# Edge encoder, attention scores and result store of a four-layer graph network: new one-hot layout, one bias product, scores widened on chip, stores per node group

## The edit

In the encoder the one-hots are laid out class by class, in pairs of lanes, against a table of the cells in which each value stands twice (`spots`). The bias is laid down by one product whose contraction runs over 33 rows, the high part in row 0 and the low part in row 32, in place of two products of one row each. In the attention, the scores no longer go through DRAM: for each group ACT scales the identity by the scores' column, PE multiplies a matrix of ones by it, and DVE copies the outcome to `srel`. DVE's stages in the attention are split and reordered. The result is stored group by group from within the last `spread`, and `store_result` is gone.

```diff
 encode_and_count
-        bias_h, bias_l, ones = p.sb("bias_h", [1, B * D], F32R), p.sb("bias_l", [1, B * D], F32R), p.sb("ones", [1, TILE], F32R)
+        bias_h, bias_hl, ones = p.sb("bias_h", [33, B * D], F32R), p.sb("bias_hl", [33, B * D], F32R), p.sb("ones", [33, TILE], F32R)
-        oh_s, oh_r = ([p.sb(f"{n}{b}", [128, 128, 8], BF16) for b in two] for n in ("oh_s", "oh_r"))
+        spots, lanes = p.sb("spots", [128, W, CELL, 2], BF16), p.sb("lanes", [128, 64, 2], BF16)
+        oh_s, oh_r = ([p.sb(f"{n}{b}", [128, 8, 64, 2], BF16) for b in two] for n in ("oh_s", "oh_r"))
...
-            for b in range(B):
-                sp.dma_start(bias[:, b, :], b_edge.rearrange("(a n) -> a n", a=1)).then_inc(consts, 16)
+            sp.wait_ge(bias_split, 1)
+            for row in (0, 32):
+                for b in range(B):
+                    sp.dma_start(bias[row:row + 1, b, :], b_edge.rearrange("(a n) -> a n", a=1)).then_inc(consts, 16)
...
-                    ins = nc.tensor.matmul(ps_c[:, k // per, (k % per) * R:(k % per + 1) * R], oh_r[b][:, :, k], oh_s[b][:, 0:R, k],
+                    ins = nc.tensor.matmul(ps_c[:, k // per, (k % per) * R:(k % per + 1) * R],
+                                           oh_r[b][:, k, :, :].rearrange("p l t -> p (l t)"),
+                                           oh_s[b][:, k, :, :].rearrange("p l t -> p (l t)")[:, 0:R],
...
-                for part in (bias_l, bias_h):
-                    nc.tensor.matmul(ps_lin[b][0:TILE, :, :].rearrange("p k d -> p (k d)"), ones[:, :], part[:, :],
-                                     start=part is bias_l, stop=False, skip_group_check=True)
+                nc.tensor.matmul(ps_lin[b][0:TILE, :, :].rearrange("p k d -> p (k d)"), ones[:, :], bias_hl[:, :],
+                                 start=True, stop=False, skip_group_check=True)
...
-                    spot = cell[:, bass.ds(n.value, 1), at_k:at_k + COUNT[m]].to_broadcast([128, rows, COUNT[m]])
-                    nc.vector.tensor_tensor(oh[b][:, 0:rows, 0:COUNT[m]], K.number[:, 0:rows, 0:COUNT[m]], spot, ALU.is_equal).then_inc(hot, 1)
+                    spot = spots[:, bass.ds(n.value, 1), at_k:at_k + classes, :].rearrange("p a c t -> p (a c) t")
+                    nc.vector.tensor_tensor(oh[b][:, 0:classes, :, :], lanes[:, :, :].unsqueeze(1).to_broadcast([128, classes, 64, 2]),
+                                            spot.unsqueeze(2).to_broadcast([128, classes, 64, 2]), ALU.is_equal).then_inc(hot, 1)
...
+            nc.vector.tensor_copy(spots[:, :, :, :].rearrange("p w c t -> p (w c) t"),
+                                  cell[:, :, :].rearrange("p w c -> p (w c)").unsqueeze(2).to_broadcast([128, W * CELL, 2])).then_inc(spread, 1)
 spread (the last one gets result=out)
+            def store(c, m, n):
+                at_least(sp, done, c + 1)
+                sp.dma_start(result[bass.ds((c * R).value, R), :], at(out, c.value)).then_inc(stored, 16)
+            pipeline(sp, W, [(3, load), (-1, store)] if result is not None else [(0, load)])
 attend, SP
-            sp.wait_ge(s_out, 1)
-            sp.dma_start(s_dram.rearrange("(w p) -> w p", p=R), s_turned[:, :]).then_inc(s_stored, 16)
-            sp.wait_ge(s_stored, 16)
-            sp.dma_start(srel[:, :], s_dram.partition_broadcast(R)).then_inc(s_in, 16)
 attend, ACT, PE and DVE at the start
+            for s in range(W):
+                if s >= 4:
+                    act.wait_ge(widened, s - 3)
+                nc.scalar.activation(diag[s % 4][:, :], K.ident[0:R, 0:R], ACT.Copy, scale=s_col[:, s:s + 1]).then_inc(diagonal, 1)
+            for j, chunks in BANKS:
+                if j >= 4:
+                    pe.wait_ge(s_in, j - 3)
+                for k, s in enumerate(chunks):
+                    pe.wait_ge(diagonal, s + 1)
+                    nc.tensor.matmul(ps_t[j % 4][0:R, k * R:(k + 1) * R], K.ones[0:R, 0:R], diag[s % 4][:, :], start=k == 0,
+                                     stop=s == chunks[-1], skip_group_check=True).then_inc(widened, 1)
+                nc.vector.tensor_copy(srel[:, chunks[0] * R:(chunks[0] + k) * R], ps_t[j % 4][0:R, 0:k * R]).then_inc(s_in, 1)
 attend, DVE's order
-            pipeline(dve, W, [(1, take_max), (0, weigh), (-2, add)])
+            pipeline(dve, W, [(2, find_members), (1, take_max), (-1, bound), (1, negate), (0, weigh), (-1, invert), (-2, add)])
```

More of the change, by code:

```diff
@@ L790, in encode_and_count @@
     with Part(nc, "encode", ctx) as p:
-        wt, bias = p.sb("wt", [D, D]), p.sb("bias", [1, B, D])
-        bias_h, bias_l, ones = p.sb("bias_h", [1, B * D], F32R), p.sb("bias_l", [1, B * D], F32R), p.sb("ones", [1, TILE], F32R)
+        wt, bias = p.sb("wt", [D, D]), p.sb("bias", [33, B, D])
+        bias_h, bias_hl, ones = p.sb("bias_h", [33, B * D], F32R), p.sb("bias_hl", [33, B * D], F32R), p.sb("ones", [33, TILE], F32R)
         two, four = range(2), range(4)
@@ L811, in encode_and_count @@
                                "rooted", "norm_done", "back", "high_ready", "low_ready"))
-        begun, chain, bias_split, cell_in, hot, counted, taken = (
-            p.sem(n) for n in ("begun", "chain", "bias_split", "cell_in", "hot", "counted", "taken"))
+        begun, chain, bias_split, cell_in, hot, counted, taken, spread = (
+            p.sem(n) for n in ("begun", "chain", "bias_split", "cell_in", "hot", "counted", "taken", "spread"))
         raw_in = [p.sem(f"raw_in{m}") for m in four]
@@ L893, in transpose_back @@
                 ins.then_inc(back, 1)
-            pe.wait_ge(consts, 16 * (B + 1))
-            pe.wait_ge(bias_split, 3)
+            pe.wait_ge(consts, 16 * (2 * B + 1))
+            pe.wait_ge(bias_split, 6)
             pipeline(pe, STEPS, [(1, transpose_in), (0, linear), (-3, transpose_back), (0, count)])
@@ L945, in f @@
                         at_least(dve, counted, c - 1)
-                    oh, rows = ((oh_s, R), (oh_r, 128))[k]
-                    at_k = k * (CLASSES + 1) + FIRST[m]
-                    spot = cell[:, bass.ds(n.value, 1), at_k:at_k + COUNT[m]].to_broadcast([128, rows, COUNT[m]])
-                    nc.vector.tensor_tensor(oh[b][:, 0:rows, 0:COUNT[m]], K.number[:, 0:rows, 0:COUNT[m]], spot, ALU.is_equal).then_inc(hot, 1)
+                    oh, at_k, classes = (oh_s, oh_r)[k], k * (CLASSES + 1) + FIRST[m], COUNT[m]
+                    spot = spots[:, bass.ds(n.value, 1), at_k:at_k + classes, :].rearrange("p a c t -> p (a c) t")
+                    nc.vector.tensor_tensor(oh[b][:, 0:classes, :, :], lanes[:, :, :].unsqueeze(1).to_broadcast([128, classes, 64, 2]),
+                                            spot.unsqueeze(2).to_broadcast([128, classes, 64, 2]), ALU.is_equal).then_inc(hot, 1)
                 return f
@@ L990, in _ @@
             flat = bias[:, :, :].rearrange("p k d -> p (k d)")
-            dve.wait_ge(consts, 16 * (B + 1))
-            nc.vector.tensor_copy(ones[:, :], K.ones[0:1, 0:TILE]).then_inc(bias_split, 1)
+            nc.vector.memset(bias[:, :, :], 0.0).then_inc(bias_split, 1)
+            nc.vector.tensor_copy(ones[:, :], K.ones[0:33, 0:TILE]).then_inc(bias_split, 1)
+            dve.wait_ge(consts, 16 * (2 * B + 1))
             nc.vector.tensor_copy(bias_h[:, :], flat).then_inc(bias_split, 1)
-            dve.wait_ge(bias_split, 2)
-            nc.vector.tensor_tensor(bias_l[:, :], flat, bias_h[:, :].bitcast(F32), ALU.subtract).then_inc(bias_split, 1)
+            dve.wait_ge(bias_split, 3)
+            nc.vector.tensor_copy(bias_hl[:, :], flat).then_inc(bias_split, 1)
+            dve.wait_ge(bias_split, 4)
+            nc.vector.tensor_tensor(bias_hl[32:33, :], flat[32:33, :], bias_h[32:33, :].bitcast(F32), ALU.subtract).then_inc(bias_split, 2)
+            nc.vector.tensor_copy(lanes[:, :, :].rearrange("p l t -> p (l t)"),
+                                  K.number[:, :, 0:1].rearrange("p l a -> p (l a)")).then_inc(spread, 1)
             dve.wait_ge(cell_in, 16)
+            nc.vector.tensor_copy(spots[:, :, :, :].rearrange("p w c t -> p (w c) t"),
+                                  cell[:, :, :].rearrange("p w c -> p (w c)").unsqueeze(2).to_broadcast([128, W * CELL, 2])).then_inc(spread, 1)
+            dve.wait_ge(spread, 2)
             pipeline(dve, STEPS, [(1, one_hots(0)), (0, take_stats), (1, one_hots(1)), (0, take_moments), (-1, normalise(0)),
@@ L1136, in at, with spread @@
     return t[:, bass.ds(w, 1), :].rearrange("p a d -> p (a d)")
-def spread(nc, ctx, K, name, g, bias, out, at_dram, a_dram=None, relu=False, residual=None):
+def spread(nc, ctx, K, name, g, bias, out, at_dram, a_dram=None, relu=False, residual=None, result=None):
     make = a_dram is not None
@@ L1154, in spread @@
             p.sem(n) for n in ("biased", "split", "product", "done", "chain", "added", "turned", "copied"))
-        front_cast, back_cast = p.sem("front_cast"), p.sem("back_cast")
+        stored, front_cast, back_cast = p.sem("stored"), p.sem("front_cast"), p.sem("back_cast")
```

(64 more changed lines are left out.)

## What the kernel has to compute

```python
edge_index = jnp.stack([src, dst])
h = jnp.maximum(_layernorm(x), 0.0)
x = x + two_gcn_convs(h, edge_index)             # layer 0
h = jnp.maximum(_layernorm(x), 0.0)              # layer 1
n = layer_norm(gelu(h @ w_node + b_node))
e = layer_norm(gelu(edge_attr @ w_edge + b_edge))        # the encoder, 50000 rows
for l in range(3):
    m = relu(relu([n[src], n[dst], e] @ msg_w1[l] + msg_b1[l]) @ msg_w2[l] + msg_b2[l])
    n = n + layer_norm([n, segment_sum(m, dst)] @ upd_w[l] + upd_b[l])
x = x + n
h = jnp.maximum(_layernorm(x), 0.0)              # layer 2
gathered = h[src]
scores = gathered @ W[0]                         # one score for each edge, by its sender
w = exp(scores - segment_max(scores, dst)[dst])
x = x + segment_sum((w / segment_sum(w, dst)[dst])[:, None] * gathered, dst)
h = jnp.maximum(_layernorm(x), 0.0)              # layer 3
x = x + two_gcn_convs(h, edge_index)
```

## Where the time went without the edit

| | |
|---|---|
| median of three runs | 3603.8 us |
| profiled execution, its own time | 3606.25 us |
| its span in the trace | 3604.4 us |
| busy share PE, DVE, ACT, POOL | 85%, 67%, 55%, 39% |
| granted TensorE clock, mean | 0.917 |
| DMA, mean over the span | 169 GB/s |

### Profiler output for the unedited kernel

One profiled execution on the slowest core, in us unless ns is written; L12 is line 12 of the kernel. 1 busy time (PEld: TensorE's weight loads), 2 busy tenths in 40 slices (PEclk: granted clock), 3 DMA queues, 4 the chain that ended last, 5 costly groups with the idle time before them and its releaser, 6 DMA issues. The chain is left out here.

```text
span 3604.4 us, 94981 instructions
## 1 busy us (share of the span) xinstructions
PE 3068.8 (85%) x24240; PEld 2831.0 (79%) x24240; DVE 2410.3 (67%) x6853; ACT 1966.9 (55%) x4522; POOL 1391.2 (39%) x1398
## 2 busy tenths in 40 slices
PE   0526999958878999999799999979999997299787
PEld 0324777738775999999599999969999997299677
DVE  4775888856666666666566666656666666699565
ACT  1233555536546666666466666646666663377344
POOL 0001222210004777776277777717777773000000
PEclk9557989969988999999899999999999998599889
DMA  1003666638654777776377777727777772222246
GB/s 29 0 1 117 215 216 215 217 112 296 221 173 137 214 215 212 216 215 191 98 214 214 214 215 213 215 74 217 214 214 215 214 214 76 81 90 71 95 172 209
DMA packets 462665, 608.49 MB, mean 169 GB/s; under 512 B 52804, under 2 KB 402943, under 8 KB 462459
## 3 DMA queue, kind: packets, MB, share of 16 engines
q1 hardware_dynamic: 398712, 422.13, 38.0%
q0 software_dynamic: 60128, 164.13, 17.5%
q10 hardware_dynamic: 3744, 21.28, 1.4%
HBM read 503.18 MB, written 104.16 MB: 168 GB/s over the span
## 5 line engine op out<-in xcount | busy, mean ns | idle before, releaser
L1703 POOL DMA_INDIRECT l_msg_got<-send_rows,l_msg_idx x1248 | 1238.8, 993 | 527.9 <-issue 473.8
L1847 ACT ACTIVATE l_msg_hid_t<-l_msg_ps,l_b 128x256 f32<-128x256 f32 x1248 | 522.8, 470 | 610.5 <-PE l_msg_ps L1796 610.5
L1805 PE MATMUL l_msg_ps<-l_w,l_msg_hid_t 128*128 128x128 f32 x4992 | 658.3, 274 | 0.0
L1805 PEld LDWEIGHTS l_msg_ps<-l_w,l_msg_hid_t 128*128 128x128 f32 x4992 | 609.9, 191 | 0.0
L1790 PE MATMUL l_msg_ps<-l_msg_edge,l_we_h 128*128 128x256 f32 x2496 | 599.1, 303 | 0.0
L1744 DVE TENSOR_TENSOR l_agg<-l_agg,l_msg_ps_a 125x256 f32 x627 | 264.1, 421 | 308.8 <-issue 308.8
L1731 DVE TENSOR_TENSOR l_msg_msg_b<-l_msg_ps,l_b 128x256 f32<-128x256 f32 x624 | 264.9, 424 | 304.5 <-PE l_msg_ps L1805 303.6
L1790 PEld LDWEIGHTS l_msg_ps<-l_msg_edge,l_we_h 128*128 128x128 f32 x2496 | 429.7, 190 | 0.0
L1784 PE MATMUL l_msg_ps<-ident,l_msg_got 128*128 128x128 f32 x2496 | 376.6, 274 | 40.3 <-DMA l_msg_got<-send_rows,l_msg_idx 40.3
L1796 PE MATMUL l_msg_ps<-l_msg_oh_t,l_msg_near 125*128 125x256 f32 x2496 | 398.9, 282 | 0.0
L1838 ACT CAST l_msg_near<-l_recv_hl 125x512 fp32r x624 | 387.0, 620 | 2.6 <-issue 1.5
(11 more groups left out here) (333 smaller groups left out, 5018.0 us busy)
## 6 DMA issues: line engine op xcount, KB each, us to landing
l_msg_edge<-edges SPq DMA_DIRECT2D x624, 256.0 KB
l_spread_at<-a_cols SPq DMA_DIRECT2D x75, 800.0 KB, 4.4
edges<-encode_both SPq DMA_DIRECT2D x100, 500.0 KB, 6.3
l_msg_rel_b<-rel_rows SPq DMA_DIRECT2D x624, 64.0 KB
encode_raw<-in_edge_attr SPq DMA_DIRECT2D x100, 250.0 KB
a_cols<-l_spread_at ACTq DMA_DIRECT2D x25, 800.0 KB
l_msg_got<-send_rows,l_msg_idx POOLq DMA_INDIRECT x1248
l_spread_a<-a_rows SPq DMA_DIRECT2D x25, 782.0 KB
```

What stands on the lines that cost most here:

```text
L1703: pool.indirect_dma_start(got[m][:, h, :], None, p_dram, bass.IndirectOffsetOnAxis(ap=idx[m][:, h:h + 1], axis=0)).then_inc(gathered[m], 16)
L1805: ins = nc.tensor.matmul(ps2[q][:, h, 0:D], hid_t[q][:, c, h * 128:(h + 1) * 128], M.w2[:, c, :], start=(c == 0), stop=(c == 1))
L1847: ins = nc.scalar.activation(hid_t[q][:, c, :], ps1[q][:, c, :], ACT.Relu, bias=M.b1[:, c:c + 1])
```

## A guess before measuring

PE was taken to bound the encoder, with DVE the limit after the change. Gains of 56 (encoder) + 10 (attention start) + 6 (attention steady) + 12 (end) = 84 us gave 3520 us, range 3495 to 3555 us.

## On the chip

New time over old: 0.9877, so faster.

The changed kernel takes 3562.7 us (3558.0 to 3564.4), where the kernel before takes 3603.8 us: 41.1 us less, a ratio of 0.9877 with an interval of 0.9859 to 0.9895. The forecast was 3520 us, with 84 us of gain, and the time lies above its range.

What follows compares the result with a forecast made beforehand.

Steps and rivals of the forecast that it cites:

- the encoder: Encoder stage: 100 steps at 3.85 to 3.95 us gain 60 us, less some 4 us for bias loads and doubled table; 56 us.
- The step that failed: Encoder: PE, 98% busy, sets the pace; after the change it needs about 3.1 us, so DVE at 3.8 us becomes the limit.
- The counting product: Encoder, PE: contiguous operands cut each product from 0.25 to 0.11 us of busy time, saving 0.9 us a step.
- the bias products: Encoder, PE: one bias product fewer, saving about 0.4 to 0.5 us a step.
- The length of a step: Encoder before the change: 544 matmuls in 100 us make 4.5 us a step, 100 steps.
- The rival: Encoder: new one-hots cost DVE twice their time, 1.2 us more a step, 5.0 us a step, about 3630 us; slower 0.05.
- The start of the attention: Attention start: DVE's 22.3 us idle for scores through DRAM replaced by 25 ScalarE copies and products, some 12 us; gain 10 us.
- The new order: Attention, steady: hiding DVE's short waits gives 5 to 8 us over 25 groups before PE stops it; 6 us taken.
- The result store: End of the kernel: the store fills the last 19 us; with only the last 64 KB left, 12 us go.

## Looking back

### Why the prediction was wrong

**The main cause.** The change took 41.1 us off, where 84 us were forecast, because the encoder, which was to give 56 of them, gave next to nothing: its 100 steps take 427.9 us before and 427.4 us after. They are paced by the loads of the raw edge rows. Each load runs over 125 partitions and uses only five of the 16 DMA engines, and these five were full before the change and are full after it. With each load cut into 112 and 13 partitions, nothing else changed, the changed kernel took 3492.9 us in place of 3562.7 us, and its encoder 359.8 us. With the same loads cut along the row blocks, so that both halves still ran over 125 partitions, it took 3561.0 us. And where nothing but raw loads is in the queue, at 302 to 305 us, they reach a mean share of 0.36 and 108 GB/s over 125 partitions, and 0.94 and 257 GB/s over 112 and 13.

That they are five is worked out from three numbers. A step loads 250 KB (of 1024 bytes) of raw rows and stores 500 KB and on average 195 KB. Five engines then carry 250/5 + 695/16 = 93 KB and the others 43 KB; five full engines and eleven at 0.46 have a mean share of 0.63, and 0.63 is measured in both kernels. 93 KB in 4.32 us are 22 GB/s for each of the five, and the 108 GB/s of the raw loads alone are 21.6 GB/s for each of five, so in the steady state they are full. And the small packets, 37.2 a step, rise to 41.8 with the cut by row blocks and to 60.9 with the cut by partitions, where one for each engine used makes 37, 42 and 61. By the Trainium skill, page "DMA: Bandwidth & Descriptors", section "Why a DMA increments its semaphore by 16 and not by 1", a transfer is spread over the largest number of engines up to 16 that divides the slowest dimension of both sides; that is 5 for 125 and 16 for 112. The mean share, the small packets and both cuts agree with it; the views of the profile give no share for each engine.

**The step that failed.** I had written that PE sets the encoder's pace, from PE at 98% and DVE at 85%, and that DVE becomes the limit once PE needs less. A third limit stood level with PE. A mean share of 0.63 over all engines looked like room, and I did not ask whether the transfers use all of them. The profile of before had signs of it: the store of the counts took 2.4 us to issue and 7.4 us to land, where the shortest took 0.37 us and 2.0 us, and the raw loads alone, at 302 to 305 us, came to a share of only 0.36. With the cut by partitions the store takes 0.38 us and 2.5 us. That PE was nearly as slow as the transfers, before, is shown by the kernel before with the same cut: 4.19 us a step in place of 4.32 us, with PE still 97% busy, and 3589.6 against 3605.5 us.

**What the removed work was worth.** The counting product was forecast at 0.11 us of busy time and measured 0.10 us, against 0.25 us before; the bias products went from (38.1 + 30.2)/75 = 0.91 us to 41.2/76 = 0.54 us a step, 0.37 us less where 0.4 to 0.5 us were forecast. By the Trainium skill, page "SBUF — State Buffer", section "Door 1: The DMA port swizzle", SBUF is read in lines of 16 bytes and an access that crosses to a new line pays a penalty; the old one-hots were read at a step of just 16 bytes, and the 403 ns that became 251 ns agree. With the raw loads cut by partitions in both kernels, the change shortens the 100 steps by 54.9 us, where 60 us were forecast for them and 56 us with the longer start; the last store of edges comes 62.4 us earlier. So the work removed was worth about what I said, behind a limit that I had not seen. That it comes so close is luck in part: I had the step fall from 4.5 to about 3.9 us, and it falls from 4.19 to 3.63 us, so both were some 0.3 us too long.

**The length of a step was off too.** I took 4.5 us from 544 matmuls in 100 us, but a few matmul records are missing there; from the first to the last step it is 4.32 us. DVE's 85% of that is 3.66 us, not 3.8, and in the changed kernel with its loads cut by partitions the step is 3.63 us with DVE at 100%, where I had forecast 3.85 to 3.95 us for a DVE at its limit.

**The rival did not come.** Had the new one-hots, with an innermost run of two elements, cost DVE twice their time, the kernel would have been slower. They take 540 and 547 ns for 768 elements, where the old ones took 541 ns for 768 and 537 ns for 750.

**The other three terms were a little small.** The start of the attention was forecast at 10 us and gave 13.1 us: the 25 scaled copies, at 385 ns each and not 276, and their products overlap and take 8.4 us together, and 9.5 us pass from the scores to the reduction over them, not 12. The new order was forecast at 6 us and gave 10.4 us. With DVE's old order and its single buffer put back in the changed kernel, it took 3572.5 us, and the 25 maxima took 210.1 us from the first to the last, as before the change, against 199.8 us. PE had 6% of idle time in a group of 8.76 us to give, and it gave 0.43 us of it. The result store was forecast at 12 us and gave 14.4 us: 3.5 us follow the last sum, not 17.9 us. What follows the last maximum took back 1.0 us. Together 36.9 us, where 28 us were forecast.

**What stays open.** With the old encoder put back in the changed kernel the median is 3570.4 us, 7.7 us above the changed kernel's, with overlapping intervals, though its trace shows the encoder as long as ever (427.8 us). That trace is of its fastest run, 3560.5 us, and does not show where the other three lost 8 to 14 us. The unchanged stages between encoder and attention vary between 2316 and 2326 us in seven traces, for no reason that was found, and that would cover the difference; whether the changed encoder gives some of it was not settled. Nor was it shown how much TensorE's granted clock had to do with the 4.19 us a step of the kernel before with its loads cut: it was 0.98 there, and 0.91 without the cut.

### What to carry to other kernels

A low mean share of the DMA engines is no proof of room: ask over how many partitions each transfer runs, and work out the share that a few full engines would give. If it matches the measured one, suspect the transfers, and look for a stretch in which only these loads are in flight: here it showed a share of 0.36 before the change. An issue that takes 2.4 us where the shortest takes 0.37 us, and a landing after 7.4 us in place of 2.0 us, are signs of the same.

When the busiest engine stands at 98% and the stage has other work in flight, the gain from taking work off that engine cannot be forecast until the next limit is known. Relieve both at once, or try each alone: here the cut by partitions alone gave 15.8 us, the changed encoder alone shortened its 100 steps by 0.5 us in all, and on top of the cut it shortens them by 54.9 us.

### What the runs showed of the hardware that was not expected

Two loads over 112 and 13 partitions are much faster than one over 125, though they cost one issue more: alone in the queue they move 257 GB/s in place of 108. In the steady state the store of edges then lands in 3.4 us in place of 6.3 us, and the encoder moves 261 GB/s in place of 216.

TensorE's granted clock in the stretch of 400 to 500 us was 0.91 before, at 98% busy, 0.84 after, at 80% busy with waits for the raw rows, and 1.00 with the cut by partitions, at 79% busy. At nearly the same busy share the clock was 0.84 in one kernel and 1.00 in another. The step did not follow the clock where PE was not the limit: the changed kernel cut by row blocks had 0.88 and 4.30 us a step, without the cut 0.84 and 4.32 us.
